# A causal attention kernel: one pair of maxima moved from unit 7 of a step to unit 8, ahead of V's projection

**Trace summary.** One profiled execution on the slowest core, in us unless ns is written; L12 is line 12 of the kernel. 1 busy time (PEld: TensorE's weight loads), 2 busy tenths in 40 slices (PEclk: granted clock), 3 DMA queues, 4 the chain that ended last, 5 costly groups with the idle time before them and its releaser, 6 DMA issues.

```text
span 679.5 us, 17693 instructions
## 1 busy us (share of the span) xinstructions
PE 628.9 (93%) x7401; PEld 318.0 (47%) x7401; DVE 521.6 (77%) x884; ACT 439.9 (65%) x589; POOL 219.4 (32%) x180
## 2 busy tenths in 40 slices
PE   2379999999999999999999999999999999999996
PEld 1247544445444464545445554545454544443333
DVE  6986277676888887888788878887887887775657
ACT  3684201128787868787787778787868676767660
POOL 3567201101710232133114112320341145426985
PEclk9799999999999999999999999999999999999999
DMA  8941421321112110221112021202141122024443
GB/s 322 295 113 50 123 80 47 112 95 40 53 46 75 45 59 12 74 71 48 50 45 76 26 66 40 87 9 77 46 159 46 45 75 94 6 84 135 170 144 132
DMA packets 48507, 57.29 MB, mean 84 GB/s; under 512 B 19492, under 2 KB 25900, under 8 KB 48172
## 3 DMA queue, kind: packets, MB, share of 16 engines
q1 hardware_dynamic: 46124, 51.97, 23.5%
q10 hardware_dynamic: 2304, 4.20, 1.7%
HBM read 28.95 MB, written 9.10 MB: 56 GB/s over the span
## 4 chain that ended last, share of the span: by engine, by line
PE 79%; DVE 12%; POOL 2%; issue 2%; ACT 2%; DMA 2%; SPq 0%; ACTq 0%; DVEq 0%
PE accp L884 19%; PE fillp L785 12%; PE fillp L823 11%; PE stp L860 10%; DVE tops L1442 8%; PE stp L943 6%; PE fillp L800 6%; PE fillp L995 4%; PE stp L868 3%; PE fillp L834 2%; POOL qks L1647 1%; PE stp L740 1%; PE stp L722 1%; PE stp L953 1%; DMA sums_d<-raw 1%
## 5 line engine op out<-in xcount | busy, mean ns | idle before, releaser
L1442 DVE TENSOR_REDUCE tops<-fillp 128x4 f32<-128x512 f32 x562 | 362.8, 686 | 97.4 <-PE fillp L823 64.1
L1241 ACT ACTIVATE probs<-stp,exp_scale 128x1024 f32<-128x1024 f32 (+3 forms) x384 | 331.0, 896 | 72.7 <-PE stp L868 58.7
L884 PE MATMUL accp<-probs,va 128*32 128x512 f32 (+3 forms) x1536 | 163.6, 498 | 1.3 <-DVE raw L1478 1.3
L860 PE MATMUL stp<-qks 53*128 53x512 f16 (+3 forms) x768 | 128.3, 329 | 0.2
L823 PE MATMUL fillp<-qks 51*128 51x384 f16 (+3 forms) x816 | 117.8, 312 | 8.4 <-DVE tops L1442 8.4
L785 PE MATMUL fillp<-xs,wqks 128*128 128x256 f16 (+1 forms) x684 | 93.0, 286 | 5.3 <-POOL wqks L1655 5.3
L860 PEld LDWEIGHTS stp<-qks 53*128 53x128 f16 x768 | 37.7, 93 | 96.2 <-issue 57.5
L1635 POOL CAST pieces<-qk 128x512 f16<-128x512 f32 x32 | 19.6, 611 | 193.8 <-ACT qk L1137 193.8
L785 PEld LDWEIGHTS fillp<-xs,wqks 128*128 128x128 f16 x684 | 62.9, 98 | 28.3 <-issue 11.8
L823 PEld LDWEIGHTS fillp<-qks 51*128 51x128 f16 x816 | 41.6, 93 | 66.4 <-DVE tops L1442 60.4
L868 PE MATMUL stp<-maskb,identb 64*128 64x64 bf16 (+1 forms) x1024 | 64.0, 202 | 0.0
(11 more groups left out here) (186 smaller groups left out, 583.6 us busy)
## 6 DMA issues: line engine op xcount, KB each, us to landing
qks<-pieces SPq DMA_DIRECT2D x192, 64.0 KB
g_d<-probs ACTq DMA_DIRECT2D x16, 256.0 KB, 2.0
att<-raw SPq DMA_DIRECT2D x32, 128.0 KB
sc<-inv_d SPq DMA_DIRECT2D x7, 512.0 KB
probs<-in_L_attn_hidden_states SPq DMA_DIRECT2D x2, 1024.0 KB, 11.1
att<-w_qk SPq DMA_DIRECT2D x1, 2048.0 KB, 11.7
wqk<-w_qk SPq DMA_DIRECT2D x8, 256.0 KB, 2.7
xs<-g_d SPq DMA_DIRECT2D x2, 1024.0 KB, 6.4
```

What stands on the lines that cost most here:

```text
L860: m = pe.matmul(stp[pairs.n % 2][:, j, 0:w], k_of(u, j, ROWS_ALL, pair, kb * P, (kb + 1) * P), q_of(u, j, ROWS_ALL, pair, (c + 1) * CH - w ...
L884: m = pe.matmul(accp[VC * h:VC * (h + 1), CH - w:CH], va[b][:, kb, g * HG + h, :], probs[(exps.n // 2 - 1) % 3][:, h, 0:w], start=(kb == 0 ...
L1241: act.activation(buf[:, 2 * pair:2 * pair + 2, 0:w], stp[i % 2][:, :, 0:w], ACT.Exp, scale=exp_scale[:, 0:1]).then_inc(s_exp, 1)
L1442: dve.tensor_reduce(tops[:, at:at + CT], bank[:, :].rearrange("p (s n) -> p s n", n=P), AX.X, ALU.max)\
```

**Old kernel.**

| what | before |
|---|---|
| time, median of 3 runs | 680.91 us |
| the profiled execution's own time | 681.31 us |
| its span | 679.5 us |
| TensorE matmul busy | 628.9 us (93%) |
| VectorE busy | 521.6 us (77%) |
| ScalarE busy | 439.9 us (65%) |
| TensorE's share of the chain that ended last | 79% |
| VectorE's share of that chain | 12% |

**Task.**

```python
def block(x, w_attn, b_attn, w_proj, b_proj, ffn):      # x: 2 x 1024 x 512, f32
    xn = layernorm(x)
    q, k, v = split(xn @ w_attn + b_attn, 3)            # 32 heads of 16
    scores = einsum("bqhd,bkhd->bhqk", q, k) / 16 + alibi   # causal: -inf above the diagonal
    out = einsum("bhqk,bkhd->bqhd", softmax(scores), v)
    s = out @ w_proj + b_proj
    g = silu(ffn(xn))                                   # a dense layer with LoRA terms, gate of 16 LoRAs
    return x + s * g
```

**Change tried.** Of the pairs of maxima in units 6 to 11, the numbers were 1, 2, 1, 2, 1, 2 and are now 1, 1, 2, 2, 1, 2. TensorE computes the only pair of unit 7 between that unit's first and second scores, and goes from the product with V straight to "neg"; unit 8 computes one pair between its first scores and the first part of V, and the other where its only one was. VectorE follows the same order, so `normalise` now stands one pair earlier in its queue. The pairs themselves, their order and their number are as they were.

```diff
-PER_UNIT = NM // NU
...
-def count_of(n):
-
-    return 2 * PER_UNIT // 3 * (1 + n % 2)
+
+PAIRS_OF = (1, 2, 1, 2, 1, 2, 1, 1, 2, 2, 1, 2)


 def maxes_of(n, near, far):

-    at = sum(map(count_of, range(n % HALF_U)))
-    if n < HALF_U:
-        return [(1, HALF_M + at + i) for i in range(0, count_of(n), 2)] if near else []
-    return [(2, at + i) for i in range(0, count_of(n), 2)] if far else []
+    half = n // HALF_U
+    at = 2 * sum(PAIRS_OF[half * HALF_U:n])
+    fills = range(at, at + 2 * PAIRS_OF[n], 2)
+    if half == 0:
+        return [(1, HALF_M + i) for i in fills] if near else []
+    return [(2, i) for i in fills] if far else []
...
                     scores(0)
-                    if n % 2:
+                    if n % 2 or PAIRS_OF[n] == 2:
                         maxes()
                     fill(trip, u, n, plan, 0)
                     fill(trip, u, n, plan, 1)
...
-                    for j in range(count_of(n)):
+                    for j in range(2 * PAIRS_OF[n]):
```

**Forecast.** The prediction took TensorE to bound the kernel, busy for 93% of the span. Its terms, -3.3 + 0.7 + 0.8 = -1.8 us, with some small ones perhaps vanishing, led to 678.9 us, range 677.0 to 681.5.

**Outcome.** Change in run time: +1.1%.

The changed kernel takes 688.30 us (median of 5 runs, 687.06 to 689.65) against 680.91 us: ratio 1.0107, 95% interval 1.0096 to 1.0118. It is 7.4 us slower, where 678.9 us was forecast. The profiled execution took 689.65 us, with a span of 687.8 us against 679.5 us; TensorE's matmuls were busy for 631.5 us (92%), VectorE for 520.6 us (76%).

A forecast was written before the change was run, and what follows sets the result against it.

The forecast's parts named there:

- The step that failed: In seven steps VectorE reduces unit 7's pair until 299.84, normalises for 1.27 us, then reduces the moved pair until about 302.4.
- strongest way to the other side: Normalise 1.5 us earlier; load landing a microsecond later than 4.2 us behind its issue's end delays seven steps: about +7 us.
- V's waits: TensorE's 13 waits for banks ahead of V's projection (L800), 3.3 us, should go, as ScalarE drains neg's bank early.
- The two small prices: Unit 8's second pair waits for its first pair's banks: 0.7 us over seven normalise steps, 0.8 us over the first two.
- small terms: Added waits of unit 8's second pair, 0.7 us and 0.8 us in the sum; some of the small terms may vanish.

**Why the prediction was wrong.**

**The main cause.** VectorE's queue holds the reduces of the row maxima and, in every second step, the scaling of a finished part of the attention (`normalise`). With one pair of maxima moved from unit 7 to unit 8, the scaling, which stands behind unit 7, came one pair of reduces earlier in the queue, to a place where VectorE reached it 0.94 to 1.71 us before the DMA that brings its inverse sums released it. VectorE waited there 8.4 us in six steps, the reduces behind it came late, and TensorE, which needed the `fillp` banks that they free, waited 1.05 to 1.81 us in each. With the scaling put back behind the moved pair and all else of the change kept, the kernel took 676.59 us instead of 688.30 us, 11.7 us less and 4.7 us under the kernel before (681.28 us beside it). With the load made earlier instead, and the scaling left where the change has it, it took 679.36 us. With the scaling alone moved in the kernel before, that kernel took 698.45 us instead of 681.28 us. The three agree on one cause.

**The step that failed.** The prediction's sum had VectorE reduce unit 7's pair until 299.84 and then "normalise for 1.27 us" at once, and so took the load for landed by then: it put the wait for the load at nothing and gave no reason for it. In the trace before, the scaling began at 301.38 without a wait, which says only that the load had been released by that time. But the DMA packets in the same trace say more. The load's issue began at 295.05, and these are its packets from 299.84 to 301.38 (queue, packets, MB, share of 16 engines):

```profile
q1 hardware_dynamic: 18, 0.04, 11.0%
```

So 18 of its 136 packets were still to come at 299.84, and the last of them moved at 300.74. In the six steps the last packet stands 5.1 to 5.7 us behind the start of the issue, where the prediction's sum allowed 4.79 us (299.84 less 295.05). In the changed kernel the scaling began another 0.50 to 1.01 us behind the last packet, 5.74 to 6.49 us behind the start of the issue. By the least of these, an estimate, the load before was released no earlier than 301.24, so that it was at most 0.14 us ahead of its use in this step. The old order was almost as early as the load allowed, and the change asked for it 1.5 us sooner. The prediction named this chain as its strongest way to the other side, with "about +7 us, for 686 us" if the load came a microsecond late, but gave slower only a chance of 0.13 and left it out of the sum. That danger came true: VectorE waited 1.4 us in the mean in six steps, and the misplaced scaling cost 11.7 us.

**A rule that fits.** The Trainium skill, "TensorE: Matmul & The Clock Gate", section "Architectural detail: the array is 16× 32×32, not 1× 128×128", says that VectorE's queue is strictly first in, first out. The trace agrees: the moved pair's reduces were ready at 303.8 and were held until 305.66 by a scaling that waited for 1.35 us and ran for 1.28 us.

**V's waits.** The prediction said that TensorE would no longer wait for a bank ahead of V's projection. That was right: 13 waits, 3.3 us, became none. The term was mis-sized, in the kernel's favour: a step without the scaling shrank by 0.41 to 0.44 us, not by the 0.25 us of the wait. Before, V began 0.50 us behind the start of the last mask matmuls (300.42 to 300.92), of which the trace calls 0.26 us idle; in the changed kernel the next matmuls there begin 0.09 us behind (303.36 to 303.45). So this stop cost some 0.41 us (0.50 less 0.09): besides the 0.26 us shown as idle, the last mask matmuls ran out with nothing behind them.

**The two small prices.** The prediction charged 0.1 us in each of seven steps because the second pair of maxima behind V would find VectorE still busy with the scaling and the moved pair. With the load in time it is 0.13 to 0.15 us (31.29 against 31.16 us in one step), and in six steps, not seven: the seventh scaling of this size stands behind unit 5 of its step, where the change moved nothing. In the first two steps, where V has one part, the prediction put a new wait at 0.4 us, and so each step 0.15 us longer (0.4 less 0.25); the wait is 0.26 us, and the steps take 30.14 us instead of 30.05 us, 0.09 us longer. The stated sum of -1.8 us gives 679.1 us; the forecast of 678.9 us leans 0.2 us on small terms that "may vanish".

**The clock, which was in no term.** In two of the six steps TensorE's pause was 1.80 and 1.81 us, and the clock granted behind it was 0.50 of full speed, 1.2 GHz, for a little over 3 us. The two pauses stand at the end of these rows:

```profile
241.74 0.28 PE L823 MATMUL fillp<-qks 51*128 51x256 f16 x2 [1.80 <-DVE tops L1442]
...
562.42 0.28 PE L823 MATMUL fillp<-qks 51*128 51x256 f16 x2 [1.81 <-DVE tops L1442]
```

A view of the changed kernel by microseconds, behind the pause that ended at 241.74 (the granted clock is the third number from the end):

```profile
241.00:242.00 1.00, 0.27 (x8) 0.28 (x8) 0.59 (x1) 0.00 (x0) 1.00 (x1) 1.00 0.30 111
242.00:243.00 1.00, 1.00 (x12) 0.20 (x8) 0.74 (x2) 0.00 (x0) 1.00 (x1) 0.50 0.24 86
243.00:244.00 1.00, 1.00 (x8) 0.00 (x0) 0.55 (x1) 0.00 (x0) 0.94 (x2) 0.50 0.35 129
244.00:245.00 1.00, 1.00 (x14) 0.60 (x12) 0.00 (x0) 0.29 (x1) 0.92 (x2) 0.50 0.19 70
245.00:246.00 1.00, 1.00 (x16) 0.32 (x10) 0.94 (x2) 0.95 (x2) 1.00 (x1) 0.79 0.35 129
```

Against the kernel with the scaling put back, these two steps are 3.44 and 3.49 us longer, 1.6 to 1.7 us more than their pauses; the other four are longer by their pauses (1.05 to 1.48 us) and 0.11 to 0.12 us. So the clock took some 3.1 us (two times 1.5 to 1.6) of the 12.8 us that the six steps lost against that kernel in the profiled executions (689.65 and 676.44 us).

**What adds up.** The good part of the change is worth 4.7 us, more than twice the 1.8 us forecast; the misplaced scaling costs 11.7 us of medians, and 7.0 us is left as the loss. Measured were 7.4 us against the 680.91 us of the first comparison; beside the later runs the kernel before took 681.28 us, 0.4 us more.

**What to carry to other kernels.**

When a change moves work on one engine, read what else stands in that engine's queue and moves along: here a scaling came one pair earlier, and it turned a gain of 4.7 us into a loss of 7.4 us. A reader that never waits may be just in time: its start is only a latest bound on when its data landed. Before moving it forward, read from the DMA packets in the trace when the data land, or put the reader behind the work that others wait for. Give a named danger with a large price its share of the sum or of the range; here the range ended at 681.5 us, below the 686 us that the prediction named itself.

**What was not expected of the hardware.**

The load of 512 KB of inverse sums (32 KB in memory, each row read for 16 partitions) takes 6.11 us from issue to release in the step shown, and 5.74 to 6.49 us in the six, while the loads of 512 KB of the hidden states took 4.2 us in the median in the kernel before. The Trainium skill, "DMA: Bandwidth & Descriptors", section "Anatomy of one DMA — SWDGE (gpsimd) path", gives for GpSimd's path a fit of 2.0 us plus the bytes over 436,000 per us; for 512 KB that is an estimate of 3.2 us. The measured 6.11 us, on SyncE's queue and not GpSimd's, is nearly twice that. The trace shows where the time goes. By the DMA share and GB/s of the changed kernel (the last two numbers of each row), nothing moves at first, and then only half of the 16 engines' time is used:

```profile
298.00:299.00 1.00, 1.00 (x11) 0.90 (x10) 1.00 (x2) 1.00 (x2) 0.00 (x0) 1.00 0.00 0
...
300.00:301.00 1.00, 1.00 (x12) 0.16 (x12) 0.93 (x3) 1.00 (x2) 0.76 (x2) 1.00 0.50 176
301.00:302.00 1.00, 1.00 (x28) 0.63 (x24) 0.64 (x2) 0.56 (x2) 1.00 (x1) 1.00 0.50 131
302.00:303.00 1.00, 1.00 (x13) 0.16 (x8) 1.00 (x2) 0.66 (x1) 0.00 (x1) 1.00 0.50 131
```

The first of its 128 packets of 4 KB starts 1.40 us behind the start of the issue, the last packets move at 303.96, and the scaling starts 0.50 us later. The load's access pattern has 8 heads outermost, and 8 packets of 4 bytes close it; no run here changes the pattern, so why only half of the engines' time is used is not shown.

The clock did not follow the length of the pause alone. In the changed kernel it fell behind pauses of 1.80 and 1.81 us and not behind those of 1.05 to 1.48 us. With the scaling alone moved in the kernel before, TensorE paused for 2.17 to 2.56 us in six steps; four of these show a clock of 0.95, and two, with pauses of 2.56 and 2.51 us, show 1.00. What tells these apart was not tried.
